# Codes of an edge read in place out of its record, instead of out of ACT's copies

**Profiler page.** One profiled execution on the slowest core, in us unless ns is written; L12 is line 12 of the kernel. 1 busy time (PEld: TensorE's weight loads), 2 busy tenths in 40 slices (PEclk: granted clock), 3 DMA queues, 4 the chain that ended last, 5 costly groups with the idle time before them and its releaser, 6 DMA issues.

```text
span 7722.9 us, 266564 instructions
## 1 busy us (share of the span) xinstructions
PE 6025.7 (78%) x100278; PEld 5346.3 (69%) x100279; DVE 4764.2 (62%) x7117; ACT 3983.1 (52%) x6935; POOL 4107.4 (53%) x4193
## 2 busy tenths in 40 slices
PE   4666666666766676766667599999969999999998
PEld 3455555555555555555555488888869999999998
DVE  3677778777777777777778899999940011110000
ACT  2566666666666666666666578888820000003333
POOL 0677777777777777777777388888810000000000
PEclk6787878788878777777878799999989999999999
DMA  6788888888888889888887599999978888889998
GB/s 197 231 266 248 262 253 262 250 254 261 258 257 253 261 247 265 245 260 253 261 255 210 172 310 316 318 318 316 317 228 264 266 280 278 278 253 202 203 204 166
DMA packets 1739304, 1969.72 MB, mean 255 GB/s; under 512 B 896197, under 2 KB 1403383, under 8 KB 1738055
## 3 DMA queue, kind: packets, MB, share of 16 engines
q1 hardware_dynamic: 1333896, 1343.53, 60.6%
q10 hardware_dynamic: 304534, 455.61, 18.6%
q0 software_dynamic: 100000, 158.60, 6.5%
HBM read 1258.29 MB, written 621.93 MB: 243 GB/s over the span
## 4 chain that ended last, share of the span: by engine, by line
PE 44%; issue 15%; DVE 13%; DMA 9%; ACT 9%; POOL 5%; ACTq 3%; DVEq 1%; SPq 1%; POOLq 0%
PE pG L2007 10%; DMA cA<-stg 7%; PE pT L1902 6%; ACT stg L2215 4%; POOL recB L1320 4%; PE pT L2007 3%; PE pG L2059 3%; PE pG L2046 2%; PE pG L1971 2%; PE pR L2007 2%; PE pT L1906 2%; DVE msum L1688 2%; PE pG L1858 2%; ACT dfar L2182 1%; DVE doh L1507 1%
## 5 line engine op out<-in xcount | busy, mean ns | idle before, releaser
L1320 POOL DMA_INDIRECT recB<-rec,qpos x3125 | 3066.2, 981 | 1201.7 <-issue 976.4
L1902 PE MATMUL pT<-soh,doh 128*128 128x128 bf16 x10600 | 1649.2, 255 | 871.1 <-ACT stg L2215 827.0
L2215 ACT CAST stg<-pT 128x512 fp8e4<-128x512 f32 x2650 | 1481.0, 586 | 606.5 <-PE pT L1902 493.5
L1902 PEld LDWEIGHTS pT<-soh,doh 128*128 128x128 bf16 x10600 | 983.6, 113 | 1042.8 <-ACT stg L2215 940.4
L1906 PE MATMUL pT<-car,qidb 128*128 128x256 fp8e4 x2597 | 868.8, 335 | 0.0
L1515 DVE TENSOR_REDUCE val<-pG 128x5 f32<-128x490 f32 x628 | 415.8, 662 | 619.6 <-PE pG L1869 617.1
L1971 PE MATMUL pG<-mpl,doh 128*128 128x144 bf16 x10388 | 764.6, 227 | 31.7 <-POOL mpl L1341 23.1
L1507 DVE TENSOR_TENSOR doh<-dm,pG 128x2560 bf16<-128x2560 bf16 x530 | 781.5, 1475 | 1.9 <-ACT dm L2280 1.6
L1507 DVE TENSOR_TENSOR doh<-smd,pG 128x2560 bf16<-128x2560 bf16 x530 | 782.1, 1476 | 0.0
L1971 PEld LDWEIGHTS pG<-mpl,doh 128*128 128x128 bf16 x10388 | 666.7, 96 | 63.4 <-POOL mpl L1341 50.9
L1338 POOL TENSOR_TENSOR mpl<-mpl 128x480 f32<-128x480 f32 x530 | 523.0, 987 | 287.5 <-ACT mpl L2305 286.1
(11 more groups left out here) (248 smaller groups left out, 14878.7 us busy)
## 6 DMA issues: line engine op xcount, KB each, us to landing
recB<-zt ACTq DMA_DIRECT2D x100, 2425.5 KB
brec<-recB SPq DMA_DIRECT2D x477, 495.0 KB
erec<-recB SPq DMA_DIRECT2D x477, 495.0 KB, 5.5
cl<-cA SPq DMA_DIRECT2D x80, 2560.0 KB, 10.8
cA<-stg ACTq DMA_DIRECT2D x530, 320.0 KB
cl<-cA SPq DMA_DIRECT2D x40, 2720.0 KB, 11.2
drow<-dlD SPq DMA_DIRECT2D x157, 640.0 KB
srowB<-srD SPq DMA_DIRECT2D x265, 320.0 KB, 5.8
```

The source lines that it names most:

```text
L1320: p.indirect_dma_start(recF, bass.IndirectOffsetOnAxis(ap=qpos[:, s, c:c + 1], axis=0), rec[:, s, c, :], None).then_inc(s_sc[s], 16)
L1902: ins = t.matmul(bank[:, h * 256 + b * 128:h * 256 + b * 128 + 128], doh[:, o, 2 * e + b, h * 128:(h + 1) * 128], soh[:, o, 2 * e + b, :], ...
L2215: a.copy(stg[:, o, :, e * 256:(e + 1) * 256], B8[6 + (g * 5 + e) % 2][:, :].rearrange("p (h x) -> p h x", h=2), saturate=False).then_inc(e ...
```

**Old kernel.**

- median of 3 executions: 7731.3 us (7726.04 to 7743.76)
- profiled execution, its own time: 7724.81 us
- its span: 7722.9 us
- mean granted TensorE clock: 0.869 of full speed
- busy: PE / PEld / DVE: 6025.7 / 5346.3 / 4764.2 us
- busy: ACT / POOL: 3983.1 / 4107.4 us

**Computes.**

```python
h = relu(layernorm(x));  x = x + segment_sum(edge_weight[:, None] * h[dst], src, N) @ weight + bias
h = relu(layernorm(x));  x = x + (1 + eps) * h + segment_sum(relu(h[src] + edge_attr), dst, N)
h = relu(layernorm(x))   # with self loops, twice:
for _ in range(2): z = segment_sum(w[:, None] * z[dst], src, N)     # w = dinv[src] * dinv[dst]
h = relu(layernorm(x));  x = x + segment_sum(h[src] * norm[:, None], dst, N)
```

**Change tried.** The two columns of codes in a record now hold each code twice as bf16 in the 4 bytes where one f32 stood. ACT writes these pairs into `rec`, and the empty records hold pairs of -1. DVE's one-hots take their codes from `brec` and `erec` in place; `smd`, `dm5`, ACT's copies into them (`places`, `codes`) and their semaphores are gone. DVE waits for the loads themselves, ACT's `smK` copy too, and the load of a bucket has a new wait so that `smK` has read the slot before.

```diff
@@ DVE, set-up
-            ch.put(v.memset(zt[:, :, 97:99], -1.0))
+            ch.put(v.memset(zt_u[:, :, 97:99, :], -1.0))
@@ DVE, first stage: columns, windows
-                v.wait_ge(e_sm, c + 1)
+                v.wait_ge(l_b[r], K * 64 + (g // 5 * 32 + 32))
                 reached(v, e_ca, c * 5 - 5)
-                one_hots(soh[:, o, :, :], smd[:, r, :, 0, :], GB, 128, ioA)
-                v.wait_ge(l_b[r], K * 64 + (g // 5 * 32 + 32))
+                one_hots(soh[:, o, :, :], brec_u[:, r, :, 97, :], GB, 128, ioA)
...
-                one_hots(doh[:, o, :, :], smd[:, r, :, 1, :], GB, 256, ioA)
+                one_hots(doh[:, o, :, :], brec_u[:, r, :, 98, :], GB, 256, ioA)
@@ DVE, second stage: spread
-                    v.wait_ge(m_dm, c + 1)
+                    v.wait_ge(k_e[r], K * 32 + (g // 5 * 16 + 16))
                     reached(v, m_sc, c - 4)
-                    one_hots(doh5[:, r, :, :], dm5[:, r, :, :], GB, 256, ioB).then_inc(m_do, 1)
+                    one_hots(doh5[:, r, :, :], erec_u[:, r, :, 98, :], GB, 256, ioB).then_inc(m_do, 1)
@@ ACT, first stage
-                a.copy(rec[:, s, :, 97], srcl[:, bass.ds(ncol(K, s), SB)])
-                a.copy(rec[:, s, :, 98], dlK[:, bass.ds(ncol(K, s), SB)]).then_inc(e_me, 1)
+                a.copy(rec_u[:, s, :, 97, :],
+                       srcl[:, bass.ds(ncol(K, s), SB)].unsqueeze(2).to_broadcast([128, SB, 2]))
+                a.copy(rec_u[:, s, :, 98, :],
+                       dlK[:, bass.ds(ncol(K, s), SB)].unsqueeze(2).to_broadcast([128, SB, 2])).then_inc(e_me, 1)
...
-            def places(K, g):
-                c = K * JG + g
-                r = g % 5
-                a.wait_ge(l_b[r], K * 64 + (g // 5 * 32 + 32))
-                reached(a, e_pl, c - 4)
-                a.copy(smd[:, r, :, :, :],
-                       brec[:, r, :, 97:99].unsqueeze(3).to_broadcast([128, GB, 2, 2])).then_inc(e_sm, 1)
...
-                a.copy(smK[:, g * GB:(g + 1) * GB], smd[:, g % 5, :, 0, 0])
+                a.wait_ge(l_b[g % 5], K * 64 + (g // 5 * 32 + 32))
+                a.copy(smK[:, g * GB:(g + 1) * GB], brec_u[:, g % 5, :, 97, 1])
@@ ACT, second stage
-                def codes(K, g):
-                    c = K * JG + g
-                    r = g % 5
-                    a.wait_ge(k_e[r], K * 32 + (g // 5 * 16 + 16))
-                    reached(a, m_do, c - 4)
-                    a.copy(dm5[:, r, :, :], erec[:, r, :, 98:99].to_broadcast([128, GB, 2])).then_inc(m_dm, 1)
@@ SyncE, load_bucket and load_group
                 held(sp, e_ag, c - 4)
+                held(sp, e_cv, (c - 5) * 5 + 1)
...
                     held(sp, m_ad, c - 4)
-                    held(sp, m_dm, c - 4)
```

More of the change, by code:

```diff
@@ L1065, in build @@
         brec = pha("brec", [128, 5, GB, RB], F32)
-        smd = pha("smd", [128, 5, GB, 2, 2], BF16)
         smK = pha("smK", [128, JG * GB], BF16)
@@ L1089, in build @@
         far = phb("far", [128, GB * 128], BF16)
-        dm5 = phb("dm5", [128, 5, GB, 2], BF16)
         doh5 = phb("doh5", [128, 5, GB, 256], BF16)
@@ L1124, in build @@
         brec_u = upper(brec, "p r b (c two) -> p r b c two")
+        rec_u = upper(rec, "p s t (c two) -> p s t c two")
+        erec_u = upper(erec, "p r b (c two) -> p r b c two")
+        zt_u = upper(zt, "p j (c two) -> p j c two")
         rm_u = upper(rm, "p r b (c two) -> p r b c two")
@@ L1156, in build @@
         e_hm = sem("e_hm")
-        (e_sm, e_r1, e_pl, e_ag, e_ad, e_ca, e_cv, e_tp, e_tc) = \
-            [sem(f"g_{k}") for k in ("sm", "r1", "pl", "ag", "ad", "ca", "cv", "tp", "tc")]
+        (e_r1, e_pl, e_ag, e_ad, e_ca, e_cv, e_tp, e_tc) = \
+            [sem(f"g_{k}") for k in ("r1", "pl", "ag", "ad", "ca", "cv", "tp", "tc")]
         l_ea = [sem(f"l_ea{k}") for k in range(3)]
@@ L1176, in build @@
         t_tp, t_cp, t_mm, t_ad = [sem(f"w_{k}") for k in ("tp", "cp", "mm", "ad")]
-        m_sT, m_do, m_ga, m_ad, m_re, m_r1, m_pl, m_sc, m_ev, m_dm = again(10)
+        m_sT, m_do, m_ga, m_ad, m_re, m_r1, m_pl, m_sc, m_ev = again(9)
         m_fr, m_sU = again(2)
@@ L2246, in slot @@
                 first = len(gs) - (len(SUMMED[s]) - 1)
-                if known and (K, s) == (1, 1):
-                    places(0, 0)
                 for b, g in gs[:max(first, 0)]:
@@ L2300, in step @@
                     o = g % 2
-                    if not (known and K == NK - 1 and g >= JG - 2):
-                        codes(K + (g + 2) // JG, (g + 2) % JG)
                     a.wait_ge(m_ad, c + 1)
@@ L2308, in step @@
                         (none_away if o else distances)(K + n // JG, n % JG)
-                codes(0, 0)
-                codes(0, 1)
                 distances(0, 1)
```

**Effect.** Faster: a run takes 0.52% less time than it did.

The changed kernel takes 7689.9 us where the kernel before, run beside it, took 7728.7 us: a ratio of 0.9948, 95% interval [0.9937, 0.9958], or 39 us less. The profiled executions have spans of 7684.2 (after) and 7722.9 us.

What follows compares the result with a forecast made beforehand. The prediction took GpSimd's scatters to bound the first stage and DVE the second, with ACT bounding neither. Only the tail's 3 to 5 us counted: 7731 less about 4 gives 7727 us, range 7710 to 7742 us.

Steps and rivals of the forecast that it cites:

- GpSimd's 0.30 us before nearly every scatter is its own issue: First stage: GpSimd's scatters set the pace, 1.28 to 1.30 us each; its waits for others are 4 of 735.6 us idle.
- ACT is busy 63%, so its copies are in slack: First stage: ACT's 386 copies into smd (79.1 us) and DVE's 143.6 us of waits for them cost no time.
- The sum: Whole kernel: 7731 us less about 4, giving 7727 us.
- The tail: 3 to 5 us: Ten buckets behind the last scatter: DVE's wait for smd ends, saving 0.3 to 0.5 us a bucket, 3 to 5 in all.
- The second stage: nothing, since DVE sets its step: 530 groups: DVE is busy 596 of 600 us, step 2.57 us; removing 0.194 us of ACT per group gains nothing.
- DVE's one-hots take the same time out of records: One-hots on DVE: expected to keep their 1476 and 1475 ns with pairs 396 bytes apart.

Runs made afterwards that it cites:

- e1: The kernel before, copies kept, with 80 already-met waits ahead of ACT's first-stage loop: 7689.9 us, 1.0006 of the kernel before.
- e3: The changed kernel with 45 already-met waits ahead of ACT's first-stage loop: 7799.4 us, 1.0143 of the kernel before.

**Why the prediction was wrong.**

The kernel became 39 us faster (0.9948 [0.9937, 0.9958]) where 4 us had been forecast. The main cause is in the first stage: GpSimd no longer starts a chunk's scatters late. Before the change ACT's round through one chunk was longer than the about 77 us in which GpSimd scatters a chunk, and at 19 chunk boundaries GpSimd waited for it, up to 4.1 us and 32.0 us in all. The change made that round shorter in two ways. It took about 2.0 us of work a turn out, and it took twenty instructions out of ACT's loop, and eleven ahead of it, after which ACT no longer stands still at each turn of the loop to fetch the loop's code again (a refetch): 4.98 us at the branch down to 0.26 us, and 191 packets of q14 down to none (1000 to 4000 us). After it GpSimd is late nowhere, and the scatter stretch is 34.0 us shorter, of 38.7 us between the two profiled executions. That these late starts are the gain is read from the traces; how the 32 us divide between work and refetch isn't shown, nor is the size steady: in a second comparison the same change brought 13 us.

How that is known. Followed back from the 19 late scatters of the kernel before, the chain of waits goes through ACT's stall at the branch 17 times. With 80 idle instructions set ahead of ACT's loop in the kernel before, copies kept, the trace has neither the refetch nor a late scatter; this gained no time (7689.9 us against 7688.9 us), since the kernel before was at the fast end in that comparison. With 45 of them in the changed kernel, which has no copies, the refetch came back (4.92 us), a second stall with it (5.26 us), GpSimd was late at 45 boundaries by 106.7 us, and the kernel took 7799.4 us, 1.0143 of the kernel before. With both kernels' loops started at one place and two such stalls in each, the kernel with the copies took 7888.9 us and the one without 7792.4 us, so work on ACT counts as well once ACT's round is the longer one.

- *GpSimd's 0.30 us before nearly every scatter is its own issue, waits for anybody else are 4 us, so the scatter is the pace and ACT lies in slack.* This is the step that failed. The pace was right as a floor: from chunk to chunk no trace has a mean below 76.9 us. But the idle time put down to "issue" held 32 us that was waiting: total, number and longest were 976.4 us, 3100 and 4.4 us, and a constant 0.30 us would not have a longest of 4.4. The names of releasers alone were believed.
- *ACT is busy 63%, so its copies are in slack.* The share says nothing on a round with 6.6 us of idle time in it at one place: among ACT's waits from 1000 to 4000 us, 251.3 us in 38 turns for "issue" ahead of `rec`, the first work of ACT's loop, and 74 to 76 us after the change. The sum had no term for the length of the program at all; it went by durations of what was removed. The copies' 0.214 us each, ten a turn, 2.1 us, is about what they cost (1.97 us) where ACT sets the pace.
- *The tail: 3 to 5 us.* Right in kind and a little high: from the last scatter to the last eviction 54.2 us before and 51.4 after, 2.7 us less, and in all traces 53.3 to 54.2 us with the copies and 50.8 to 52.0 us without.
- *The second stage: nothing, since DVE sets its step.* Right, though the step was added up too long: 2.57 us from the lengths of single instructions, which overlap, where 464 groups in 1100 us make 2.37 us. The stage took 4.3 us less in the profiled pair, but with the copies kept and only the loop of the first stage moved it took 1313.0 us, with the first-stage change alone 1313.9 us, and 1312.8 us with the whole change. Over all traces it is 1313.0 to 1317.1 us with its copies and 1311.5 to 1314.9 us without, in the mean 1314.5 and 1313.1 us, so they are worth about 1 us of it.
- *DVE's one-hots take the same time out of records.* Right: 1476, 1474 and 814 ns with the pairs 396 bytes apart, against 1476, 1475 and 813.

How much of the 32 us each half would have returned alone stays open. Worked out from the 19 gaps of the kernel before, a round shorter by 4.7 us (the refetch) closes all of them, and one shorter by 1.97 us (the work) closes 26.5 us; both are estimates that take the gaps one by one. A kernel without the copies but with the loop's place and length of before was tried and came out with a longer stall. Open too is why the kernel before varies: beside the changed kernel it took 7728.7 us in the first comparison and about 7695 us in a later one, where the same change brought 13 us (0.9984 [0.9974, 0.9993]) and its late starts were 7 with 10.4 us. In two more comparisons, each on another chip, it took 7688.9 and 7691.3 us, and on the first of these the change in the first stage alone made it 7684.9 us, 0.9994 [0.9984, 1.0004], about the 4 us of the forecast. So 39 us is the gain of one comparison, and the forecast was nearer where the kernel before was faster.

The refetch took 5.0 us a turn in both traces of the kernel before. ACT's idle time for its stores of `stg` was 68.6 us in the first and 42.3 us in the later one (1000 to 4000 us); that the rest of the round varies by a few us a turn, and the loss only counts above 76.9 us, would make such a difference, but this is argued, not shown.

Two other things went along with the change and have no experiment of their own. PE's refetch at its own branch, 5.0 to 7.3 us, came in 11 turns before and 4 after; six of the 19 late starts, 7.9 of the 32.0 us, follow one closely, but none of the seven of the later comparison does, with 11 such turns as well. And TensorE's granted clock from 1000 to 4000 us was 0.79 before and 0.81 after; it was 0.82 in a kernel without copies whose ACT was refetched and which was late at 47 boundaries, so a higher clock alone doesn't keep GpSimd on time. What either is worth of the 39 us isn't shown. The same change was worth 0.52% in the first comparison (ratio 0.9948) and 0.16% in the later one (0.9984).

**What to carry to other kernels.**

A loop's code has a length and a place, and an edit that removes or adds a few instructions on one engine, even ahead of the loop, can switch a refetch of about 5 us a turn on or off: here 80 more ahead of the loop took it from 5.0 to 0.25 us at the branch (e1), and 45 more from 0.26 to 4.92 us (e3). Look for idle time put down to "issue" at the first instruction of a loop, and at the queues of kind "instruction" in the window of the loop. Put an engine's whole round, stalls included, beside the pace of the engine that bounds the stage, and not its busy share. Before a gain is called a property of a change, compare both kernels more than once: here the same edit brought 39 us and 13 us. In a row of waits, compare the longest with the mean before calling the total an engine's own rhythm.

**What the runs showed of the hardware.**

The worst place put the changed kernel 110 us above the kernel before (7799.4 us against 7688.9 us on that chip), nearly three times what the change had gained.
